# Row stores and first maxima on ScalarE's DMA queue, and a liquid cell held as a running sum in PSUM

**Profile.** One profiled execution on the slowest core, in us unless ns is written; L12 is line 12 of the kernel. 1 busy time (PEld: TensorE's weight loads), 2 busy tenths in 40 slices (PEclk: granted clock), 3 DMA queues, 4 the chain that ended last, 5 costly groups with the idle time before them and its releaser, 6 DMA issues. The chain is left out here.

```text
span 1957.7 us, 30764 instructions
## 1 busy us (share of the span) xinstructions
PE 1705.1 (87%) x10564; PEld 792.0 (40%) x10564; DVE 1263.8 (65%) x3381; ACT 1040.0 (53%) x1734; POOL 183.4 (9%) x282
## 2 busy tenths in 40 slices
PE   5489999999897779799999989947898989985997
PEld 3222322222433342588888543322232323233664
DVE  2478989898378328655555444446898989836233
ACT  4246767677354644355555442433576767743442
POOL 0200000000100010000000340020000000010563
PEclk9678999999898869999999988966898989996998
DMA  3311111100200030500000000032111110025112
GB/s 121 91 50 37 42 42 42 42 23 24 65 1 0 1 97 1 151 1 1 1 1 1 1 0 1 1 80 60 34 45 45 44 45 23 23 71 172 39 43 91
DMA packets 60768, 80.77 MB, mean 41 GB/s; under 512 B 13472, under 2 KB 41688, under 8 KB 60312
## 3 DMA queue, kind: packets, MB, share of 16 engines
q1 hardware_dynamic: 57256, 72.12, 12.1%
q0 software_dynamic: 2496, 5.14, 1.0%
q10 hardware_dynamic: 864, 1.57, 0.3%
HBM read 45.56 MB, written 35.56 MB: 41 GB/s over the span
## 5 line engine op out<-in xcount | busy, mean ns | idle before, releaser
L375 ACT ACTIVATE att_probs<-att_s 128x1024 f32<-128x1024 f32 (+3 forms) x640 | 538.6, 900 | 314.7 <-PE att_s L413 198.5
L335 DVE TENSOR_REDUCE att_pmax<-att_p 128x1 f32<-128x512 f32 x768 | 484.5, 683 | 69.3 <-PE att_p L400 64.8
L400 PE MATMUL att_p<-kb,qb 64*128 64x512 bf16 (+3 forms) x1280 | 360.0, 382 | 47.1 <-DVE att_pmax L335 25.5
L432 PE MATMUL att_acc<-att_probs,vb 128*9 128x512 f32 (+3 forms) x2560 | 324.1, 561 | 0.0
L413 PE MATMUL att_s<-qb,kb 64*128 64x512 bf16 (+3 forms) x1280 | 277.5, 376 | 36.7 <-DMA qb<-att_turned 31.6
L400 PEld LDWEIGHTS att_p<-kb,qb 64*128 64x128 bf16 x1280 | 97.2, 95 | 411.9 <-DVE att_pmax L335 229.8
L334 DVE CUSTOM_DVE_ANT_0 att_masked<-att_p,consts 128x128 bf16<-128x128 f32 (+3 forms) x512 | 232.2, 484 | 39.7 <-PE att_p L400 38.5
L1097 PE MATMUL moa_s_ps<-keys,queries 128*128 128x512 f32 (+3 forms) x352 | 133.4, 485 | 8.0 <-ACT moa_probs L1221 6.2
L1114 PEld LDWEIGHTS moa_acc<-values,moa_turned 128*128 128x128 f32 x1024 | 121.5, 192 | 11.6 <-issue 11.0
L1114 PE MATMUL moa_acc<-values,moa_turned 128*128 128x128 f32 x1024 | 124.8, 275 | 0.0
L1221 ACT ACTIVATE moa_probs<-moa_s_ps,moa_negmax 128x512 f32<-128x512 f32 x128 | 86.2, 685 | 49.1 <-DVE moa_negmax L1187 42.7
(11 more groups left out here) (313 smaller groups left out, 2230.7 us busy)
## 6 DMA issues: line engine op xcount, KB each, us to landing
o_parts<-att_o_sb SPq DMA_DIRECT2D x62, 256.0 KB, 2.4
band<-moa_turned SPq DMA_DIRECT2D x8, 512.0 KB, 4.2
exp_w_sb<-in_L_ffn_w SPq DMA_DIRECT2D x4, 1024.0 KB, 10.2
att_strips<-o_parts SPq DMA_DIRECT2D x12, 256.0 KB, 3.5
near<-band SPq DMA_DIRECT2D x16, 192.0 KB, 3.8
kb<-k_rows SPq DMA_DIRECT2D x28, 96.0 KB
qb<-q_rows SPq DMA_DIRECT2D x28, 96.0 KB
choice_rows<-in_empty_rows SPq DMA_DIRECT2D x1, 2515.5 KB, 10.6
```

The lines of the kernel that those rows point to most:

```text
L335: else: dve.tensor_reduce(place, p1[:, bank, 0:w], AX.X, ALU.max).then_inc(s_free, 1)
L375: act.activation(probs[:, x%N_PROBS, :, 0:w], s2[:, x%2, :, 0:w], ACT.Exp).then_inc(s_exp, 1)
L400: mm = pe.matmul(p1[:, bank, 0:w], qb[head(h), u, i*P:(i+1)*P], kb[head(h), u, k0:k0+w], start=True, stop=True)
L432: mm = pe.matmul(acc[strip:strip+HD+1, f:QB], vb[:, 2*n+h, t, :], probs[:, e%N_PROBS, h, 0:w], start=(t == 0 or (t == 1 and b > 0)), stop= ...
```

**Old kernel.**

| what | value |
|---|---|
| median time of 3 runs | 1952.86 us (1948.09 to 1957.55) |
| the profiled execution's own time | 1959.53 us |
| its span | 1957.7 us |
| TensorE busy | 1705.1 us (87%) |
| VectorE busy | 1263.8 us (65%) |
| ScalarE busy | 1040.0 us (53%) |
| mean granted TensorE clock | 0.906 |
| liquid cell, first product to last result | 547.0 to 621.5 us |
| tanh of 128x512 in the liquid cell (ScalarE) | 0.58 us |
| copy of 128x512 in attention, between exponentials, with no table load beside it (ScalarE) | 0.60 us |
| one load of ScalarE's function table | 1.28 us |
| six bf16 filler products in a normalisation at the full clock; the last ScalarE step beside them | 1.46 us; 0.79 us |
| issue of one q or k row store by SyncE | 0.60 us |

**Task.**

```python
xn = _ln(x, g_attn, b_attn)
q, k, v = split(xn @ qkv_w + qkv_b)              # 16 heads, head width 8
attn = softmax(causal(q @ k.T / sqrt(8))) @ v
attn = attn @ out_w + out_b
x = x + attn
ctx = attn; xs = _ln(x, g1, b1); vs = 0
def step(xs, vs):                                # 8 times, DT = 0.1
    u = tanh(ctx @ w_ctx + xs @ w_x + b_inl)
    vn = vs + DT * (u - xs - vs)
    return xs + DT * vn, vn
x = x + xs
h = gelu(_ln(x, g2, b2) @ ff_w1 + ff_b1)
x = x + (h @ ff_w2 + ff_b2)
```

**Patch.** The twelve late row stores of each attention are issued by ScalarE in place of SyncE, and so is the DMA of the first chunk's maxima; SyncE keeps the loads. Six bf16 products are put behind the last turn back in each of the four normalisation stages. In the liquid cell the value before the tanh stays in PSUM from step to step, and each step adds `w_x/100 @ speed` to it, where `speed` is ten times the velocity `vn` of the reference. VectorE is left with two operations a step and block; GpSimd adds up the state (100 times xs), and ScalarE copies `speed` to PSUM for VectorE. A bf16 product with zeros stands before each product, and ten filler products before the first. The loops are unrolled.

```diff
@@ -271,6 +271,7 @@
                 head_rows.load(sp, n, part)
             def max_rows(k):
                 n, b = CHUNKS[k]
+                if k == 0: return
                 if k >= 2: sp.wait_ge(s_rows[k%2], 32*(k//2))
                 sp.wait_ge(s_free, RING_NO["turn", k]+1)
                 for h in range(2):
@@ -288,10 +289,7 @@
                 for half in range(2): sp.dma_start(sums[:, b, half, :], parts[half][:, HD, :].rearrange("h (j s) -> h j s", s=SEGMENT)).then_inc(s_back[b], 16)
                 if b == FINAL[NB-1]: return
                 for half in range(2): sp.dma_start(strips[:, half, cols], parts[half][:, 0:HD, :]).then_inc(s_back[b], 16)
-            for b in range(EARLY_BLOCKS, NB):
-                for w in range(2):
-                    for kind in "hml": head_rows.store(sp, b, w, kind)
-                head_rows.load_first(sp, b-1)
+            for r in range(1, len(FIRST_RANGES)): head_rows.load_first(sp, r)
             for kind, x in MOVE_ORDER:
                 if kind == "load": load(*x)
                 elif kind == "rows": max_rows(x)
@@ -367,6 +365,12 @@
 
         @block.scalar
         def _(act):
+            for b in range(EARLY_BLOCKS, NB):
+                for w in range(2):
+                    for kind in "hml": head_rows.store(act, b, w, kind)
+            act.wait_ge(s_free, RING_NO["turn", 0]+1)
+            for h in range(2):
+                act.dma_start(qb[HALF*h+MROW:HALF*h+MROW+2, CHUNKS[0][0]%3, CHUNKS[0][1]*QB:(CHUNKS[0][1]+1)*QB], turned[8*h:8*h+8, 0, :]).then_inc(s_rows[0], 16)
             for kind, x in SCALAR_ORDER:
                 if kind == "exp":
                     _, w = unit_cols(x)
@@ -569,6 +573,7 @@
                 if t < len(steps): ln.turn(pe, t)
                 for _ in range(FILLERS): pe.matmul(unused_ps[:, :], c.filler[:, 0:P], c.filler[:, :], start=True, stop=True)
                 if t: ln.turn_back(pe, t - 1)
+            for _ in range(FILLERS): pe.matmul(unused_ps[:, :], c.filler[:, 0:P], c.filler[:, :], start=True, stop=True)
 
         @block.vector
         def _(dve):
@@ -659,62 +664,95 @@
             head_rows.load_first(sp, 0)
 
 
+LIQUID_WARMERS = 10
+
+
 def liquid(nc, tag, c, ctx_in, w_ctx, w_x, bias, xs, x2, dst):
 
 
     STEPS = 8
+    GAIN = 100.0
     with ExitStack() as ctx:
         sb = lambda n, s: ctx.enter_context(nc.sbuf_tensor(tag + n, s, F32))
         sem = c.semaphores.of(tag)
-        drive = sb("drive", [P, S])
-        change = sb("change", [P, 2, QB])
+        state = sb("state", [P, NB, QB])
+        speed = sb("speed", [P, NB, QB])
+        pull = sb("pull", [P, NB, QB])
+        nothing = ctx.enter_context(nc.sbuf_tensor(tag + "nothing", [P, P], BF16))
+        w_small = sb("w_small", [P, D])
         u_ps = ctx.enter_context(nc.psum_tensor(tag + "u_ps", [P, NB, QB], F32))
-        v_ps = ctx.enter_context(nc.psum_tensor(tag + "v_ps", [P, NB, QB], F32))
-        s_drive_ps = sem("drive_product"); s_zero = sem("v_zeroed")
-        s_pre = sem("before_tanh"); s_u = sem("u_ready"); s_change = sem("change_ready"); s_v = sem("v_ready"); s_xs = sem("xs_ready")
+        target_ps = ctx.enter_context(nc.psum_tensor(tag + "target_ps", [P, 2, QB], F32))
+        speed_ps = ctx.enter_context(nc.psum_tensor(tag + "speed_ps", [P, 2, QB], F32))
+        s_w = sem("weights_scaled"); s_state = sem("state_ready"); s_u = sem("u_ready"); s_target = sem("target_ready")
+        s_pull = sem("pull_ready"); s_speed = sem("speed_ready"); s_moved = sem("state_moved"); s_copy = sem("speed_copied"); s_none = sem("zeros_ready"); s_warm = sem("warmed"); s_dst = sem("dst_ready")
+        units = [(n, b) for n in range(STEPS) for b in range(NB)]
+        N = len(units)
         block = ctx.enter_context(nc.Block())
 
         @block.tensor
         def _(pe):
-            for b in range(NB):
-                mm = pe.matmul(u_ps[:, b, :], w_ctx[:, :], ctx_in[:, b * QB:(b + 1) * QB], start=True, stop=True)
-                mm.then_inc(s_drive_ps, 1)
-            with pe.Fori(0, STEPS) as n:
-                for b in range(NB):
-                    cols = slice(b * QB, (b + 1) * QB)
-
-                    pe.wait_ge(s_xs, n * NB + b + 1)
-                    pe.matmul(u_ps[:, b, :], c.ident[:, :], drive[:, cols], start=True, stop=False)
-                    pe.matmul(u_ps[:, b, :], w_x[:, :], xs[:, cols], start=False, stop=True).then_inc(s_pre, 1)
+            for _ in range(LIQUID_WARMERS): pe.matmul(target_ps[:, 1, :], c.filler[:, 0:P], c.filler[:, :], start=True, stop=True).then_inc(s_warm, 1)
+            for u, (n, b) in enumerate(units):
+                cols = slice(b * QB, (b + 1) * QB)
+                if n == 0:
+                    pe.matmul(u_ps[:, b, :], w_ctx[:, :], ctx_in[:, cols], start=True, stop=False)
+                    pe.matmul(u_ps[:, b, :], w_x[:, :], xs[:, cols], start=False, stop=True).then_inc(s_u, 1)
+                else:
+                    if u == NB:
+                        pe.wait_ge(s_w, 1)
+                        pe.wait_ge(s_none, 1)
+                    pe.wait_ge(s_speed, u - NB + 1)
+                    pe.matmul(u_ps[:, b, :], nothing[:, :], c.filler[:, :], start=False, stop=True, skip_group_check=True)
+                    pe.matmul(u_ps[:, b, :], w_small[:, :], speed[:, b, :], start=False, stop=True, skip_group_check=True).then_inc(s_u, 1)
 
         @block.scalar
         def _(act):
+            act.activation(w_small[:, :], w_x[:, :], ACT.Copy, scale=1.0 / GAIN).then_inc(s_w, 1)
             for b in range(NB):
-                act.wait_ge(s_drive_ps, b + 1)
-
-                act.activation(drive[:, b * QB:(b + 1) * QB], u_ps[:, b, :], ACT.Identity, bias=bias).then_inc(s_xs, 1)
-            with act.Fori(0, STEPS) as n:
-                for b in range(NB):
-                    act.wait_ge(s_pre, n * NB + b + 1)
-                    act.activation(u_ps[:, b, :], u_ps[:, b, :], ACT.Tanh).then_inc(s_u, 1)
+                act.activation(state[:, b, :], xs[:, b * QB:(b + 1) * QB], ACT.Copy, scale=GAIN).then_inc(s_state, 1)
+            def copy_speed(u):
+                act.wait_ge(s_speed, u + 1)
+                if u >= 2: act.wait_ge(s_pull, u - 1)
+                act.activation(speed_ps[:, u % 2, :], speed[:, units[u][1], :], ACT.Copy).then_inc(s_copy, 1)
+            act.wait_ge(s_warm, LIQUID_WARMERS)
+            for u, (n, b) in enumerate(units):
+                act.wait_ge(s_u, u + 1)
+                if u >= 2: act.wait_ge(s_speed, u - 1)
+                act.activation(target_ps[:, u % 2, :], u_ps[:, b, :], ACT.Tanh, bias=bias).then_inc(s_target, 1)
+                if u >= 1 and u - 1 < N - NB: copy_speed(u - 1)
+
+        @block.gpsimd
+        def _(pool):
+            pool.memset(nothing[:, :], 0.0).then_inc(s_none, 1)
+            for u, (n, b) in enumerate(units):
+                if n == 0: pool.wait_ge(s_state, b + 1)
+                else: pool.wait_ge(s_pull, u - NB + 1)
+                pool.wait_ge(s_speed, u + 1)
+                pool.tensor_tensor(state[:, b, :], state[:, b, :], speed[:, b, :], ALU.add).then_inc(s_moved, 1)
 
         @block.vector
         def _(dve):
-            dve.memset(v_ps[:, :, :], 0.0).then_inc(s_zero, 1)
-            dve.wait_ge(s_zero, 1)
-            with dve.Fori(0, STEPS) as n:
-                for b in range(NB):
+            def pull_back(u):
+                n, b = units[u]
+                dve.wait_ge(s_moved, u + 1)
+                if n == STEPS - 1:
                     cols = slice(b * QB, (b + 1) * QB)
-                    dve.wait_ge(s_u, n * NB + b + 1)
-                    dve.tensor_tensor(change[:, b % 2, :], u_ps[:, b, :], xs[:, cols], ALU.subtract).then_inc(s_change, 1)
-                    dve.wait_ge(s_change, n * NB + b + 1)
-                    dve.scalar_tensor_tensor(out=v_ps[:, b, :], in0=v_ps[:, b, :], scalar=0.9, in1=change[:, b % 2, :],
-                                             op0=ALU.mult, op1=ALU.add).then_inc(s_v, 1)
-                    dve.wait_ge(s_v, n * NB + b + 1)
-                    dve.scalar_tensor_tensor(out=xs[:, cols], in0=v_ps[:, b, :], scalar=0.01, in1=xs[:, cols],
-                                             op0=ALU.mult, op1=ALU.add).then_inc(s_xs, 1)
-            dve.wait_ge(s_xs, (STEPS + 1) * NB)
-            dve.tensor_tensor(dst[:, :], x2[:, :], xs[:, :], ALU.add).then_inc(s_zero, 1)
+                    dve.scalar_tensor_tensor(out=dst[:, cols], in0=state[:, b, :], scalar=1.0 / GAIN, in1=x2[:, cols],
+                                             op0=ALU.mult, op1=ALU.add).then_inc(s_dst, 1)
+                else:
+                    dve.wait_ge(s_copy, u + 1)
+                    dve.scalar_tensor_tensor(out=pull[:, b, :], in0=speed_ps[:, u % 2, :], scalar=-0.9 * GAIN, in1=state[:, b, :],
+                                             op0=ALU.mult, op1=ALU.add).then_inc(s_pull, 1)
+            for u, (n, b) in enumerate(units):
+                dve.wait_ge(s_target, u + 1)
```

(8 more changed lines are left out.)

**Effect.** Run time went down by 2.5%.

The changed kernel took 1906.57 us (median; 1892.44 to 1911.52 in four runs) against 1954.39 us before (1948.09 to 1957.55 in four). The ratio is 0.975 with a 95% interval of 0.9725 to 0.9776, which is 49 us less (44 to 54 us). The profiled execution took 1907.09 us, with a span of 1905.3 us.

What follows compares the result with a forecast made beforehand. The prediction took SyncE's queue to delay attention's starts and VectorE to bound the liquid cell; 18 us from each, with the normalisations' products about even, made 36 us saved and 1917 us, range 1903 to 1934.

Steps and rivals of the forecast that it cites:

- both terms: Start of both attentions, 18 us saved, and liquid cell with its closing addition, 18 us saved.
- The two waits at the start of attention: TensorE's waits for second block and first maxima: 11 us saved in layer 0, 9 us in layer 1.
- the first wait: Attention's start: without six store issues of 0.60 us on SyncE's queue, the second block lands about 3.9 us earlier.
- The second wait: Attention's start: first maxima go out as soon as they are turned, saving about 9 us more.
- What later waits would take back: Attention behind its first scores: later waits take back 2 us of the 11 and 9 us won.
- The liquid cell's pace: Liquid cell: 1.5 us a block in place of 2.055, 32 times, 17.8 us saved.
- The slower side: Liquid cell: tanh and copy each force a 1.28 us table load, time about 1990 us; slower by over 0.5%: 0.04.
- The milder miss: Liquid cell: GpSimd or a lowered clock holds it at 2 us a block, time near 1932 us.
- The products behind the normalisations: Four normalisations: products end 0.3 to 0.5 us late, 1.5 us lost, about as much won by warmer next stage.

**Why the prediction was right, and which terms were too small.**

**The main cause.** The kernel got 49 us faster (44 to 54) from two things that add up. With only the new liquid cell in the kernel the time fell by 29 us (24 to 35), and the cell itself shrank from 74.8 to 50.6 us; with only the row stores and first maxima moved to ScalarE's queue it fell by 21 us (12 to 29), and the stretch from attention's first product to its first scores shrank by 10.7 and 9.4 us in the two layers. The products behind the normalisations alone changed nothing (ratio 0.9998, 0.9976 to 1.002). In the trace of the whole change the cell is 24.2 us shorter and the two starts 20.9 us, 45 us in all. The forecast was 36 us, 18 from each, and a time of 1917 us in a range of 1903 to 1934; the time came out at 1906.6. The mechanisms were right and both terms too small. Which parts of the new cell its gain needs was not run: the running sum, the third operation's move to GpSimd, the products with zeros and the ten fillers were only tried together.

**The two waits at the start of attention.** I said that TensorE waited there first for loads queued behind six stores, and then for maxima queued behind six more stores and twelve loads. Each move made alone confirmed it: with only the maxima on ScalarE's queue TensorE's wait for them fell from 9.61 to 0.41 us and the wait for the second block stayed at 8.5; with only the stores moved the block's wait fell from 8.06 to 5.3 us and 4.15 us of the maxima's wait were left, because they still stood behind the loads. I priced the first wait at 3.9 us, the time of six issues; it gave 2.6 to 2.8 us. The issues themselves came as much earlier as I said. These are the last of the second block's loads before the change and after it, and then the stretches (us; busy us and instructions of PE, PEld, DVE, ACT, POOL; granted clock; DMA share; GB/s) from the end of these issues to TensorE's start on the block:

```profile
81.54 1.89 SPq L210 DMA_DIRECT2D qb<-q_rows  x3
...
83.43:84.77 1.34, 0.01 (x2) 0.01 (x2) 0.00 (x0) 0.00 (x0) 0.00 (x0) 0.50 0.11 26
```

```profile
78.83 2.05 SPq L210 DMA_DIRECT2D qb<-q_rows  x3
...
80.88:83.41 2.53, 0.00 (x1) 0.01 (x2) 0.00 (x0) 0.00 (x0) 0.00 (x0) 0.50 0.78 222
```

Against attention's first product (72.77 and 74.04 us) the issues end 3.8 us earlier, but the block then starts 2.53 us behind them in place of 1.34, and 2.6 us are left. A likely reason is that the late stores, now issued by ScalarE beside SyncE's loads, share the DMA engines with them: in that stretch these were busy 0.78 of the time and moved 222 GB/s, where before they were busy 0.11 and moved 26 GB/s. The page "DMA: Bandwidth & Descriptors" of the Trainium skill says in "Issuing engines are not separate DMA queues" that DMAs of all issuing engines run on the same 16 DMA engines and that issuing from several saves only the sequencer's time. The trace agrees: what was won is issue time of one queue, and a little of it went back to slower transfers. The second wait I priced at 9 us, and it gave 9.0 in layer 0 (9.61 to 0.62 us). My two prices add up to 12.9 us, of which I carried 11 without a reason for the difference. That 11 came close to the measured 11.6 is in part luck: the 1.9 us taken off happened to cover the 1.3 us by which the first price was too high.

**What later waits would take back.** I took 2 us off the two starts for this, and no such loss shows. With only the queues moved, the rest of the two attentions took 432.81 and 433.99 us, against 432.35 and 434.46 before: as long as before on the sum. In the whole change the store of the first chunk's output came at 102.39 us in place of 113.90, 11.5 us ahead, and over the next 21 chunks the lead lay between 10.6 and 12.4 us; in layer 1 it was 9.3 us against the start of attention and then 8.6 to 10.8 us. The scatter of this stretch, told below, is some us, so a loss as small as 2 us is neither shown nor excluded.

**The liquid cell's pace.** I took 1.5 us a block and step, from an assumed 1.45 us for GpSimd with a hop (the signal from one engine to the next). It is 1.30 us, and 32 times the 0.2 us make 6.4 us, the whole gap of this term. Two bounds that I used were too high. VectorE's two operations of 0.68 us overlap at their edges and start 0.60 us apart, not 0.70; and GpSimd's additions, of 1.27 us each, stand 1.29 us apart. The 0.70 came from the cell before, where the second and third operation of a block each wait for the result of the one ahead and start 0.71 and 0.74 us behind it. The next block's first operation there does not wait for the one ahead:

```profile
577.39 0.69 DVE L714 SCALAR_TENSOR_TENSOR normed<-liq_v_ps,normed 128x512 f32<-128x512 f32 x1
577.99 0.68 DVE L709 TENSOR_TENSOR liq_change<-liq_u_ps,normed 128x512 f32<-128x512 f32 x1
```

It starts 0.60 us behind, and in the new cell, where VectorE works on blocks in turn so that neighbours do not depend on each other, 0.60 us is the rule. But GpSimd, busy almost without a gap, was not what held the pace: with half the width its addition took 0.73 us, and a block still took 1.30 us. What is left is the ring of ScalarE and VectorE. In the middle of the cell the copy of the speed starts at 556.25 us, the tanh behind it at 556.78, VectorE's new speed at 557.46, its pull at 558.07, and it ends at 558.75; the copy two blocks on has to wait for that pull, because the copies have two PSUM buffers. That is 2.5 us, and with the hop to the next copy 2.6 us, for two blocks. This ring is read from the starts and from ScalarE's wait of 0.22 us for the pull; a third buffer, which would test it, was not tried. GpSimd at full width stands only 0.01 us a block below the ring, so by these paces a shorter ring alone would win next to nothing: both would have to be shortened.

**The slower side.** It asked for a table load of 1.28 us at each change from tanh to copy. None came: the cell has one load, at its first tanh, and then tanh and copy alternate at 0.64 and 0.60 us. (The cell before had eight loads of 1.28 us, one for each pass of its loop, though tanh is its only function there; VectorE waited for ScalarE only once, ahead of the first step.) The page "ScalarE: Activation LUTs" of the Trainium skill says in "Table sets: the hidden batching unit" that cheap functions such as copy are in every table set; by that rule no load was due, and the trace agrees. The milder miss, a lowered clock in the cell, did not come either: the granted clock was 0.95 there, 0.97 before.

**The products behind the normalisations.** I had them cost about as much as they win. Alone they made the second and third normalisation 0.5 to 0.7 us longer, and the time did not move within some 4 us. Whether the warmer start gives anything is left open at this size.

**The rest of the trace's difference.** The two traces differ by 52.4 us, more than the 45 us of the edits. The part of layer 0's attention behind the first scores was 5.3 us shorter in the changed kernel, but the same part, with the code of before, took 428.9 us in the kernel with only the new liquid cell, and with the new code 432.8 us in the kernel with only the queues moved. Over all eight traces it lies between 427 and 433 us in layer 0 and between 428 and 434.5 in layer 1. The shortest of layer 0 had a granted clock of 0.93 and the longest of 0.91. A difference of a few us in such a stretch, read from one trace on each side, is scatter.

**What to carry to other kernels.**

At a stage's start, look at what stands ahead of the first dependent DMA in its issuing queue: an idle engine's queue can take both the blocking issues and the urgent one, and since the stage is fed in order, the wait that is removed there comes back in the whole time. In a pipeline of several engines an engine that is busy without a gap need not be the limit; follow who waits for whom, with the number of buffers, and shorten one engine to find out. And price a chain of short operations by the distance of their starts, not by their durations of 0.68 to 0.70 us: here 0.60 us where neighbours are independent, and 0.71 to 0.74 where each needs the result of the one ahead.

**What the runs showed of the hardware.**

In the changed liquid cell VectorE and GpSimd got in each other's way only where VectorE read two tensors from SBUF. The operations of the changed liquid cell on its GpSimd line and on VectorE's last line, as instructions of their lines (min/median/max ns, first and last start):

```profile
L731 POOL TENSOR_TENSOR liq_state<-liq_state,liq_speed x32: 1262/1272/1715, 538.9 to 579.5; 128x512 f32<-128x512 f32 x32
L740 DVE SCALAR_TENSOR_TENSOR h<-liq_state,h x4: 679/1013/1743, 577.5 to 581.6; 128x512 f32<-128x512 f32 x4
```

L740, with both inputs in SBUF, took up to 1.74 us beside GpSimd's last additions, which rose from 1.27 to as much as 1.72 us; three of them took 3.42 us. The two operations of the steady state, each with one input in PSUM, kept 0.67 to 0.69 us with GpSimd busy all the time. The page "GPSIMD Engine Reference" of the Trainium skill lists in "1. Specifications" contention with VectorE instructions that have two SBUF inputs. The trace agrees, and it shows what ScalarE's copy of the speed into PSUM spares the cell, though the cell without that copy was not run.
